# Perceiver layer on one core: the engine loops over the middle tiles of cross- and self-attention written out as straight code

## The edit

In `x_tiles` the loop of two passes over four tiles becomes straight code for tiles 4 to 11, and in `s_tiles` the loop of three passes over two units becomes straight code for units 1 to 6. Both functions are used by four engines. Tile and unit numbers are then constants where they were register values; the order of operations and of waits on each engine is as before.

```diff
--- before.py
+++ after.py
@@ -382,10 +382,9 @@
             for t in range(4):
                 for p in range(XP):
                     step(t, p, True, True, t > 0, t, t // 2)
-            with eng.Fori(0, 2) as h:
-                for tp in range(4):
-                    for p in range(XP):
-                        step(4 * h + 4 + tp, p, True, True, True, tp, 2 * h + 2 + tp // 2)
+            for t in range(4, NT - 4):
+                for p in range(XP):
+                    step(t, p, True, True, True, t % 4, t // 2)
             for t in range(NT - 4, NT):
                 for p in range(XP):
                     step(t, p, t < NT - 2, True, True, t % 4, t // 2)
@@ -394,10 +393,9 @@
 
             for r in range(2, 2 * SU):
                 step(0, r, True, False, 0)
-            with eng.Fori(0, NF // 2 - 1) as h:
-                for par in (1, 0):
-                    for r in range(2 * SU):
-                        step(2 * h + 2 - par, r, True, True, par)
+            for u in range(1, NF - 1):
+                for r in range(2 * SU):
+                    step(u, r, True, True, u % 2)
             for r in range(2 * SU):
                 step(NF - 1, r, True, True, 1)
```

## The program it belongs to

```python
def reference(x, ctx_512, ...):
    x = x + _L0_xattn_ref(_ln(x), ctx_512, ...)  # 16 heads, 257 keys of width 64 for each batch, rope, softmax
    x = x + _L0_attn_ref(_ln(x), ...)            # 32 query heads, 8 key heads, 32 causal positions, rope, softmax
    x = x + _L0_ffn_ref(_ln(x), ...)             # silu(gate) * up, hidden width 1024
    return x
```

## Baseline

| what | value |
|---|---|
| time, median of 3 | 1149.24 us |
| profiled execution: time | 1150.66 us |
| profiled execution: span | 1148.7 us |
| instructions in the profile | 28781 |
| busy TensorE matmul / weight load | 1106.4 us (96%) / 906.5 us (79%) |
| busy VectorE | 826.4 us (72%) |
| busy GpSimd | 665.0 us (58%) |
| busy ScalarE | 587.8 us (51%) |
| mean granted TensorE clock | 0.993 |
| instruction DMA queues | 1.33 MB in 81 packets and 0.39 MB in 48 |

### Profiler output for the unedited kernel

How to read it: one execution, slowest core, us unless ns; L and a number is a source line. 1 busy time by engine, 2 the same in 40 slices (tenths; PEclk the granted TensorE clock), 3 DMA queues, 4 the chain that set the end, 5 groups by cost and what they waited for, 6 DMA issues and landing times. The chain is left out here.

```text
span 1148.7 us, 28781 instructions
## 1 busy us (share of the span) xinstructions
PE 1106.4 (96%) x9696; PEld 906.5 (79%) x9696; DVE 826.4 (72%) x1949; ACT 587.8 (51%) x1728; POOL 665.0 (58%) x838
## 2 busy tenths in 40 slices
PE   6989999999999999999988899999999999999998
PEld 5857777777777777777756688878878888799998
DVE  5757767787765777666765888777877879676774
ACT  3425454555454554545554576666666767622221
POOL 0258777877766776776884755555544546512221
PEclk8999999999999999999999999999999999999999
DMA  9313122222222222222332100000000000000000
GB/s 330 135 33 93 56 65 66 65 65 57 58 72 59 56 61 66 61 57 75 126 105 72 77 2 2 1 2 1 1 2 1 2 1 2 1 11 10 18 18 19
DMA packets 26561, 57.68 MB, mean 50 GB/s; under 512 B 3136, under 2 KB 7616, under 8 KB 24768
## 3 DMA queue, kind: packets, MB, share of 16 engines
q1 hardware_dynamic: 26432, 55.96, 15.7%
HBM read 53.86 MB, written 2.10 MB: 49 GB/s over the span
## 5 line engine op out<-in xcount | busy, mean ns | idle before, releaser
L876 PE MATMUL ps<-rounded 128*128 128x256 f32 (+1 forms) x1376 | 414.6, 301 | 5.6 <-issue 2.5
L877 PE MATMUL ps<-rounded 128*128 128x256 f32 (+1 forms) x1376 | 391.5, 284 | 0.0
L878 PE MATMUL ps<-rounded 128*128 128x256 f32 (+1 forms) x1376 | 391.5, 284 | 0.0
L876 PEld LDWEIGHTS ps<-rounded 128*128 128x128 f32 x1376 | 259.9, 189 | 74.1 <-issue 68.1
L878 PEld LDWEIGHTS ps<-rounded 128*128 128x128 f32 x1376 | 260.8, 190 | 1.5
L877 PEld LDWEIGHTS ps<-rounded 128*128 128x128 f32 x1376 | 260.6, 189 | 1.4
L564 POOL TENSOR_TENSOR words<-words 128x256 f32<-128x256 f32 (+1 forms) x128 | 128.8, 1006 | 155.4 <-DVE words L1301 153.6
L718 ACT ACTIVATE words<-ps,words 128x257 f32<-128x257 f32 x256 | 119.5, 472 | 160.9 <-DVE words L1282 160.9
L811 ACT COPY words<-ps 32x256 f32<-32x256 f32 x256 | 93.0, 363 | 58.2 <-PE ps L1085 55.9
L1296 DVE TENSOR_TENSOR words<-ps,words 128x256 f32<-128x256 f32 (+1 forms) x128 | 71.2, 556 | 62.7 <-PE ps L878 59.9
L1282 DVE TENSOR_REDUCE words<-ps 128x2 f32<-128x514 f32 x128 | 87.9, 687 | 30.7 <-PE ps L908 30.7
(11 more groups left out here) (112 smaller groups left out, 2146.5 us busy)
## 6 DMA issues: line engine op xcount, KB each, us to landing
words<-in_kvT SPq DMA_DIRECT2D x64, 257.0 KB, 2.7
words<-in_kvn SPq DMA_DIRECT2D x64, 256.0 KB, 2.6
words<-in_pairs SPq DMA_DIRECT2D x8, 1024.0 KB, 6.5
words<-in_x SPq DMA_DIRECT2D x2, 1024.0 KB, 9.6
words<-in_qS SPq DMA_DIRECT2D x1, 2048.0 KB, 9.1
words<-in_gu SPq DMA_DIRECT2D x2, 1024.0 KB, 8.8
words<-in_oS SPq DMA_DIRECT2D x1, 2048.0 KB, 8.2
out<-words SPq DMA_DIRECT2D x8, 256.0 KB, 2.1
```

The lines of the kernel that those rows point to most:

```text
L876: nc.tensor.matmul(o, wh, xh, start=first and j == 0, stop=False)
L877: nc.tensor.matmul(o, wh, xl, start=False, stop=False)
L878: ins = nc.tensor.matmul(o, wl, xh, start=False, stop=last and j == n - 1)
```

## Forecast, written ahead of the run

TensorE's matmuls were taken to bound the kernel where the change acts. Three holes of 5.34 us together plus 1.8 us of lower clock made 7.1 us, so 1149.24 us would become 1142.2 us, range 1138.5 to 1146.5 us.

## Timing with the edit

Faster: a run takes 0.69% less time than it did.

The kernel after takes 1142.32 us, the median of 5 runs (1141.35 to 1142.95), against 1149.24 us before in the same session: 6.92 us less, a ratio of 0.9931 with a 95% interval of 0.9918 to 0.9944. The profiled execution after has a span of 1140.5 us, 8.2 us less than before.

What follows compares the result with a forecast made beforehand.

Steps and rivals of the forecast that it cites:

- the three idle places of TensorE: Cross-attention (2.79 us) and self-attention (1.23, 1.32 us): TensorE's holes match the loops' jumps back; together 5.34 us to save.
- fetching the program again: At the three loop jumps: engines were read as refetching their program after the jump, since no engine was named as releaser.
- the lower clock behind the long hole: Around cross-attention's 2.79 us hole: granted clock 0.91 against 1.00 next, over 20 us about 1.8 us of work.
- the two short holes: TensorE ahead of the first projection of a self-attention body: 1.23 and 1.32 us, counted without a loss of clock.
- constant waits and addresses: In the straight code: they spare the engines some register work, counted as nothing.
- other engines' savings: Where the change acts, TensorE's matmuls bound the kernel, so what another engine saves there is hidden.
- The way to the other side: 8 tiles and 6 units: a 1.3 us hole each costs 18 us, ending near 1160; slower by over 0.2%: chance 0.05.

## Review

### Why the prediction was right

The main cause: TensorE's taken jump at the end of a long loop body has to fetch the start of the body again. The branch takes 3.5 to 4.0 us, the queued matmuls cover 1.7 to 2.6 us of it, and TensorE, which sets the end, stands for the rest and another 0.3 to 0.4 us until its next matmul. Three such jumps are gone. Matching the same matmul in both traces, they gave 4.4, 1.8 and 1.9 us; the time fell by 6.9 us, from 1149.24 to 1142.32 us, where 1142.2 was forecast.

- *That the three idle places of TensorE (2.79, 1.23 and 1.32 us) are the jumps.* Right. With TensorE alone as straight code the kernel took 1143.83 us; with the other three engines alone it took 1149.85 us and kept idle places of 2.88, 1.33 and 1.67 us.
- *That the cause is fetching the program again.* The forecast only argued it from place and number; it is now shown. The loop of the feed-forward part, with about 620 instructions a pass on TensorE, jumps back in 0.23 us, and making it straight as well gained nothing at its two jumps. Filled up with idle instructions its branch took 0.22 and 0.25 us at 1100 a pass, and 3.41 and 3.63 us at 1820, with packets of the instruction queue moving around it. The Trainium skill ("Runtime: NRT & Kernel Launch", section "Instruction fetch mechanics") says that a taken branch to a target outside a window of two pages forces a fetch of the target before execution goes on. The traces agree on the fetch, with 3.3 to 4.2 us for it, but not on two pages for TensorE: by the 256 instructions that the section gives a page, the bodies of 620 and 1100 were longer than that and were not fetched again. The same section gives TensorE room for 2048 instructions; here a body of 1820 was fetched again all the same.
- *That the lower clock behind the long hole costs 1.8 us more.* Nearly right: the jump of cross-attention cost 4.4 us in all against 2.79 + 1.8 = 4.6 forecast. The first matmul behind it came 2.9 us late, and 1.6 us more was lost in the 3.6 us behind it, with the granted clock at 0.50; over the 10 us around it was 0.83 before and 1.00 after.
- *That the two short holes cost only their idle time, 2.55 us.* Too small: they cost 1.81 and 1.92 us, 3.7 together. At the first one, the first matmul of the pass came 1.4 us late, the matmuls behind it lost another 0.1 us, and a transpose 3.3 us further on lost 0.3 us. Of this last loss, 0.25 us was idle time on "issue" that is gone after the change. It stood in the trace of before, once behind each of these two jumps, and was not counted; what TensorE waited for there stays open:

```profile
PE ps L1085 <- issue: 0.5, 2, 0.3
```

- *That constant waits and addresses are worth nothing.* Right. Within the bodies neither trace gains on the other: the kernel after was 3.46 us ahead at the start of tiles 8 to 11 and 3.44 us at their end.
- *That other engines' savings are hidden.* Right for the change as a whole, with a limit: when TensorE alone was straight, VectorE's own jump showed, as 2.25 us without work there and 1.10 us of waiting on TensorE, and that place cost 1.3 us in all. In the traces, making all four straight is what brings the whole gain.
- *The way to the other side, that a long straight program outruns its fetching.* It did not: no idle place on "issue" appeared in tiles 4 to 11 or units 1 to 6, and the 16 KB packets of instructions fell from 81 to 74.

The sum came out near the forecast partly because terms offset. The three jumps gave 8.1 us in the traces, 1 us more than the 7.1 forecast, and the medians show 6.9. That the medians met the forecast to 0.1 us is luck: the difference of 1 us lies within the scatter of the runs, since at 100 us the profiles of kernels with the same code up to there are already up to 2.2 us apart. A finer split than that is not claimed.

### What to carry to other kernels

Look at the branch records of the engine that sets the end: a backward branch of some microseconds at the end of a long body is paid once for each pass but the last, less the work that is queued ahead of it and plus what a lower clock behind it costs, while the branch of a short body, a quarter of a microsecond long, cost the matmuls here nothing. Straight code was worth the number of such long branches, and little more; on the engines that do not set the end it was worth nothing by itself. Write out all engines together: here VectorE's jump showed as soon as TensorE had lost its own.

### What the runs showed of the hardware

- A taken branch on TensorE takes 0.21 to 0.25 us for bodies of about 620 and 1100 instructions and 3.3 to 4.2 us for 1820 to 2600 (a matmul counts as two); a branch that falls through takes 0.08 us. Where between 1100 and 1820 the step lies was not tried.
- On VectorE, ScalarE and GpSimd the branch record itself was short in every run (0.04 to 0.07 us), also where 2.25 us without work follow on VectorE. Four packets of the other instruction queue (8 KB each) start in these microseconds (350 to 355 us, in the kernel with TensorE alone straight) and none after the whole change, so a fetch there is likely, but it does not show in the branch.
- After the idle 2.79 us at cross-attention's jump the granted clock fell, as after 2.88 us in the kernel with only the other engines straight (0.83 over 10 us both times); after 1.0 to 1.7 us of idling at self-attention's jumps it stayed at 1.00. After 1.8 us of idling at the change from cross- to self-attention it fell in the profiled execution before and not in that after.
